# Counting a graph's edges beside four quads instead of ten, in the preparation of a six-layer GNN kernel

## The edit

With 120 edge columns in steps of 6, `STEPS` is 5: the first four quads carry five count steps each, where ten quads carried two each; `A_COUNT` falls from 5 to 2 and `A_MID`, the pair of quads after which the permutation loop starts, from 7 to 4. The permutation loop has four passes with two steps a quad (before: three passes with three), the last two pairs of quads come with none, and the last two permutation steps follow them. GpSimd issues 40 gathers, loads its seven registers, and issues the other 40; the wait for the node table's store moves to where the table is first read, and the wait for `tables_ready` to the first heavy step.

```diff
-        A_MID = NQ // 2 - 3
-        A_COUNT = EC // (4 * CB)
+        A_COUNT = 2
+        A_MID = A_COUNT + 2
+        STEPS = EC // (2 * A_COUNT * CB)
...
-            for c in range(NT):
+            def next_of(c):
                 pool.indirect_dma_start(
                     out=ntab[:, c, 8:8 + K], out_offset=None, in_=next_tab,
                     in_offset=bass.IndirectOffsetOnAxis(ap=first_i[:, c:c + 1], axis=0)).then_inc(next_loaded, 16)
+
+            for c in range(NT // 2):
+                next_of(c)
+            pool.wait_ge(quads_ready, 1)
+            qh, nh = first_heavy(pool)
+            qm, rounds_all = first_multi(pool)
+            general = is_general(pool)
+            rounds0 = pool.value_load(scal_i[0:1, 6:7], min_val=0, max_val=K - 1)
+            plain_quads = pool.value_load(scal_i[0:1, 7:8], min_val=0, max_val=NQ - 1)
+            for c in range(NT // 2, NT):
+                next_of(c)
...
-            pool.wait_ge(tab_stored, 16)
             pool.wait_ge(zero_rows, 16 * L)
-            pool.wait_ge(quads_ready, 1)
-            qh, nh = first_heavy(pool)
-            qm, rounds_all = first_multi(pool)
-            general = is_general(pool)
...
             def stage_table(h):
+                pool.wait_ge(tab_stored, 16)
...
-            rounds0 = pool.value_load(scal_i[0:1, 6:7], min_val=0, max_val=K - 1)
-            plain_quads = pool.value_load(scal_i[0:1, 7:8], min_val=0, max_val=NQ - 1)
...
+                if l == 0:
+                    pool.wait_ge(tables_ready, 1)
+                    units_all = all_units(pool)
                 heavy_steps(l)
...
             def counts(i):
                 for b in range(2):
                     moments(i, b)
-                    count_step(4 * i + 2 * b, 0)
-                    scales(i, b)
-                    count_step(4 * i + 2 * b + 1, 1)
+                    for k in range(STEPS * (2 * i + b), STEPS * (2 * i + b + 1)):
+                        count_step(k, k % 2)
+                        if k % STEPS == 0:
+                            scales(i, b)
...
-            with dve.Fori(1, A_COUNT) as i:
+            for i in range(1, A_COUNT):
                 counts(i)
...
             for b in range(2):
                 perm_step(b, b)
-            with dve.Fori(0, NQ // 2 - A_MID) as i:
+            with dve.Fori(0, NQ // 2 - A_MID - 2) as i:
                 for b in range(2):
                     moments(A_MID + i, b)
-                    for k in range(3):
-                        perm_step(2 + 6 * i + 3 * b + k, (b + k) % 2)
-                        if k == 0:
-                            scales(A_MID + i, b)
+                    perm_step(2 + 4 * i + 2 * b, 0)
+                    scales(A_MID + i, b)
+                    perm_step(3 + 4 * i + 2 * b, 1)
+            for i in range(NQ // 2 - 2, NQ // 2):
+                for b in range(2):
+                    moments(i, b)
+                    scales(i, b)
+            for b in range(2):
+                perm_step(NQ - 2 + b, b)
```

More of the change, by code:

```diff
@@ L60, in build_gnn @@
         N_CONSTS = 12
-        A_MID = NQ // 2 - 3
-        A_COUNT = EC // (4 * CB)
-        assert EC % (4 * CB) == 0 and A_COUNT + 2 == A_MID and NQ - 2 == 6 * (NQ // 2 - A_MID)
+        A_COUNT = 2
+        A_MID = A_COUNT + 2
+        STEPS = EC // (2 * A_COUNT * CB)
+        assert EC == 2 * A_COUNT * CB * STEPS and NQ == 4 + 4 * (NQ // 2 - A_MID - 2)
         diff_i = sb("diff_i", [P, P], I32)
@@ L568, in _ @@
                 pool.wait_ge(edges_back, 16)
-            pool.wait_ge(tables_ready, 1)
-            units_all = all_units(pool)
+                pool.wait_ge(tables_ready, 1)
             def stage_table(h):
+                pool.wait_ge(tab_stored, 16)
                 nc.gpsimd.tensor_copy(tstage[:, :], pos_node_i[:, ds(within(QUAD * (qh + h), 0, NT), QUAD)]
```

## What the kernel has to compute

```python
h = relu(layernorm(x))                      # both norms over the 512 features
cnt = segment_sum(1, dst); inv = 1 / max(cnt, 1)
y = h
for i in range(3):
    agg = segment_sum(y[src], dst) * inv
    t = agg @ W_l[i].T + y @ W_r[i].T + b[i]
    y = relu(layernorm(t) * ln_g[i] + ln_b[i]) + y
x = x + y
h = relu(layernorm(x))
for l in range(3):
    neigh = segment_sum(h[src], dst) * inv
    h = h @ Ws_self[l] + neigh @ Ws_neigh[l] + bs[l]
    if l != 2:
        h = relu(h)
return x + h
```

## The kernel as it stood

| | |
|---|---|
| median of 3 runs | 2614.0 us (2611.24 to 2615.02) |
| profiled execution | 2612.05 us, span 2610.0 us |
| PE busy | 2293.1 us, 88% |
| DVE busy | 1674.8 us, 64% |
| ACT busy | 1198.1 us, 46% |
| POOL busy | 1028.4 us, 39% |

### Its profile

How to read it: one execution, slowest core, us unless ns; L and a number is a source line. 1 busy time by engine, 2 the same in 40 slices (tenths; PEclk the granted TensorE clock), 3 DMA queues, 4 the chain that set the end, 5 groups by cost and what they waited for, 6 DMA issues and landing times.

```text
span 2610.0 us, 49790 instructions
## 1 busy us (share of the span) xinstructions
PE 2293.1 (88%) x11146; PEld 1861.1 (71%) x11147; DVE 1674.8 (64%) x3240; ACT 1198.1 (46%) x2510; POOL 1028.4 (39%) x1217
## 2 busy tenths in 40 slices
PE   1152999999899998888999799999899999899998
PEld 1151777787787887666788678888688888677786
DVE  6881898577898777888777644444444444655454
ACT  3440555444665554888777533333333333212222
POOL 0185675665644321485654310311400310373533
PEclk9965999999999999999999899999999999999999
DMA  7751675443755542899888664643754644696653
GB/s 257 267 186 55 183 196 146 122 127 111 208 172 153 138 134 93 220 291 272 227 212 202 181 209 164 158 135 104 191 185 150 160 120 113 205 300 208 171 163 108
DMA packets 215586, 456.64 MB, mean 175 GB/s; under 512 B 29919, under 2 KB 31575, under 8 KB 210402
## 3 DMA queue, kind: packets, MB, share of 16 engines
q1 hardware_dynamic: 153042, 310.02, 35.2%
q0 software_dynamic: 62480, 145.96, 25.5%
HBM read 287.44 MB, written 168.92 MB: 175 GB/s over the span
## 4 chain that ended last, share of the span: by engine, by line
PE 62%; issue 9%; DVE 8%; DMA 7%; POOL 5%; ACT 4%; POOLq 1%; SPq 1%; DVEq 1%; ACTq 0%
PE bank L1071 18%; PE bank L1073 18%; PE bank L1072 18%; PE bank L1038 6%; POOL ntab L509 3%; DMA X<-h 3%; PE bank L1064 3%; DVE work L1717 2%; DVE work L1759 1%; DVE work L1722 1%; DMA X<-in_x 1%; DVE xlo L1706 1%; DMA X<-h,gstage 1%; ACT work L1229 1%; ACT work L1239 1%
## 5 line engine op out<-in xcount | busy, mean ns | idle before, releaser
L1071 PE MATMUL bank<-W,xhi 128*128 128x512 f32 x1920 | 808.6, 421 | 5.6 <-DVE xlo L1706 5.6
L1072 PE MATMUL bank<-W,xhi 128*128 128x512 f32 x1920 | 764.4, 398 | 0.0
L1073 PE MATMUL bank<-W,xlo 128*128 128x512 f32 x1920 | 764.0, 398 | 0.0
L1200 ACT CAST xhi<-bank 128x512 fp32r<-128x512 f32 x480 | 281.2, 586 | 731.5 <-PE bank L1038 726.7
L1759 DVE TENSOR_TENSOR work<-bank,bias 128x512 f32<-128x512 f32 x480 | 331.2, 690 | 396.3 <-PE bank L1073 389.3
L1706 DVE TENSOR_TENSOR xlo<-bank,xhi 128x512 fp32r<-128x512 f32 x480 | 330.2, 688 | 227.0 <-ACT xhi L1200 223.5
L664 POOL DMA_INDIRECT G<-h,stage_i x192 | 211.1, 1100 | 643.0 <-DVE V L1793 579.8
L1073 PEld LDWEIGHTS bank<-W,xlo 128*128 128x128 f32 x1920 | 365.1, 190 | 88.3
L1071 PEld LDWEIGHTS bank<-W,xhi 128*128 128x128 f32 x1920 | 366.3, 191 | 75.7 <-DVE xlo L1706 6.7
L1072 PEld LDWEIGHTS bank<-W,xhi 128*128 128x128 f32 x1920 | 367.1, 191 | 65.6
L1038 PE MATMUL bank<-ident,X 128*128 128x128 f32 x1920 | 294.2, 276 | 127.9 <-DMA X<-h,gstage 58.5
(11 more groups left out here) (248 smaller groups left out, 2828.4 us busy)
## 6 DMA issues: line engine op xcount, KB each, us to landing
h<-OUT SPq DMA_DIRECT2D x400, 256.0 KB, 3.8
X<-h SPq DMA_DIRECT2D x400, 256.0 KB, 3.9
x<-Y SPq DMA_DIRECT2D x80, 256.0 KB
XR<-x SPq DMA_DIRECT2D x80, 256.0 KB, 2.8
X<-in_x SPq DMA_DIRECT2D x10, 1024.0 KB
XR<-in_x SPq DMA_DIRECT2D x10, 1024.0 KB
h<-G SPq DMA_DIRECT2D x10, 1024.0 KB, 4.8
h<-OUT SPq DMA_DIRECT2D x10, 1024.0 KB, 4.8
```

What stands on the lines that cost most here:

```text
L1071: mm(h, hi[:, c, :], W[:, w, c, :], start=first and c == 0, stop=False, skip_group_check=True)
L1072: mm(h, hi[:, c, :], W[:, w + 1, c, :], start=False, stop=False, skip_group_check=True)
L1073: last = mm(h, lo[:, c, :], W[:, w, c, :], start=False, stop=final and c == KC - 1, skip_group_check=True)
L1200: nc.scalar.copy(xhi[:, j % 2, :, :].rearrange("p c k -> p (c k)"), psT[j % 2][:, :]).then_inc(xhi_ready, 1)
```

## Timing with the edit

New time over old: 0.9870, so faster.

The change takes the kernel from 2612.6 to 2580.55 us (medians of four runs each; 2607.4 to 2615.0 before, 2572.8 to 2581.3 after). The ratio is 0.9870, 95% interval 0.9851 to 0.9888: 32 us faster. The forecast was 2584 us, with 2573 to 2596 for 8 in 10.

What follows compares the result with a forecast made beforehand. The serial prelude before layer 0 was held to bound the kernel, GpSimd's track being longest; about 30 of 33 us saved before the gathers should arrive: 2614 - 30 = 2584 us, 8 in 10 between 2573 and 2596.

Steps and rivals of the forecast that it cites:

- GpSimd is the longer track by over 25 us: Before layer 0's X gather: X gather at 248.44 us, VectorE's permutation ready at 204.95, so GpSimd's track is longer.
- Counting beside four quads lets the gathers start near 84 us: Head of the run: counting ends near 70 instead of near 102 us, ranking takes about 14, then gathers start.
- The gathers end near 206 us, four of them for register loads: GpSimd: eighty gathers at 1.45 to 1.5 us, plus about 4 us of register loads, end near 206.
- the load term: GpSimd's register loads among the gathers: forecast to add about 4 us before the gathers end.
- VectorE's track ends nearly level, at 212 to 216 us: VectorE before layer 0: three more pairs of quads behind ranking, about 15 us each, less 33 us saved before it.
- The layers behind shift whole: After the X gather: about 30 of the 33 us arrive and all layers move earlier by that, 2614 - 30 = 2584.
- The strongest way to be slower: Permutation and last stores follow the gathers, gathers slow to 1.9 us: X gather after 250, time about 2620 us.

## Looking back

### Why the prediction was right, and which of its steps were not

**The main cause, shown.** The kernel is faster because GpSimd's 80 gathers of the neighbour lists start at 77.5 instead of 116.8 us. This brings the first gather of h0's rows for layer 0 (the X gather) from 248.44 to 211.30 us and TensorE's first transpose of layer 0, which reads these rows, from 251.95 to 216.17 us. What follows takes about the same time. Seven kernels bear this out. Beside the kernels before and changed they are: the kernel before with only GpSimd's program changed (register loads among the gathers, two waits moved); the changed kernel with GpSimd's program as before; the changed kernel with one wait that holds GpSimd's first gather to 95 or to 115 us; and the changed kernel with three permutation steps a quad in three pairs of quads, in place of two in four pairs:

| kernel | gathers start | X gather | first transpose | median time | time less first transpose |
|---|---|---|---|---|---|
| before | 116.83 | 248.44 | 251.95 | 2613.1 | 2361.1 |
| before, GpSimd's program changed | 115.23 | 239.67 | 243.26 | 2604.3 | 2361.0 |
| changed, gathers held to 115 us | 115.32 | 232.32 | 235.74 | 2597.0 | 2361.3 |
| changed, gathers held to 95 us | 95.37 | 220.59 | 224.02 | 2587.4 | 2363.4 |
| changed, GpSimd's program as before | 76.80 | 218.07 | 221.50 | 2583.2 | 2361.7 |
| changed | 77.46 | 211.30 | 216.17 | 2580.6 | 2364.4 |
| changed, three permutation steps | 76.80 | 209.92 | 214.42 | 2574.3 | 2359.9 |

The time of the kernel before is here the median of the eleven runs that stood beside the experiments. The last column is a median less a moment of one profiled execution, and stays within 4.5 us while the times spread over 39. With the profiled execution's own time in place of the median it reads from 2355.4 to 2365.1 us, so a difference of a few us between two rows of the table is not to be explained.

The 32 us come apart like this. With the gathers held to 115 us and VectorE's program as changed, 16.5 us were given back. GpSimd's changed program alone was worth 8.8 us in the kernel before. The 7.2 us between those two kernels (2604.3 and 2597.0) are no matter of the start, which is the same within 0.1 us: they are the time by which the gathers lengthen when they run beside VectorE's preparation of the weights (80 gathers busy for 89.9 against 82.3 us). The kernels before and changed both pay that, as counting, weights and gathers moved forward together. VectorE's changed program alone saved 29.9 us and GpSimd's alone 8.8; together they saved 32, not 38.7. Once the gathers start early the X gather waits for the last quad's store, and TensorE for VectorE, so GpSimd's changed program brings the first transpose forward by only 5.3 us there against 8.7 in the kernel before; the other 3 us are within what two rows of the table can differ by.

**"GpSimd is the longer track by over 25 us": right.** With VectorE's counting untouched and only GpSimd's end shortened, the kernel gained 8.8 us at once; the permutation, ready at 203.2 us there, lay 36 us ahead of the X gather.

**Counting beside four quads lets the gathers start near 84 us: the mechanism right, the size 6.5 us too cautious.** A count step was priced at 2.25 us, the sum of its three instructions' durations; these overlap a little, and ten of them came every 2.01 us. A quad took 3.2 us beside its steps instead of 4, the ranking 12.9 us instead of 14, and the load landed 1 us sooner. The start came 39.4 us earlier: some 19 of them for six quads that now come behind the ranking, 12 for six count steps that fit in before the load lands, 5.5 for VectorE's waits for the loads of the quads beside which it counted, and 2 for the load and the ranking.

**The gathers end near 206 us, four of them for register loads: the load term was wrong.** The last was issued at 193.21 us. The pitch was as forecast (1.465 us against 1.45 to 1.5), but the seven register loads among the gathers cost nothing: the gap where they lie is 0.31 us, as between any two gathers. Behind the store of the table, where they stood before, they and the waits beside them had cost 7.1 of the 10.35 us from that store to the X gather; with only GpSimd's program changed 3.2 us were left. From the last gather to the store of the table 9 us were allowed, and it took 10.7 (8.0 before), as the wait for the gathers' landing grew from 1.5 to 3.9 us.

**VectorE's track ends nearly level, at 212 to 216 us: nearly level is right, the order wrong.** The permutation was ready at 207.64 us and the last quad's store issued at 204.54. The sum let GpSimd's own work set the X gather, at 218 us. The table's store was issued at 203.87, and GpSimd then waited 5.5 us for the last quad's store; the X gather came at 211.30. The wait for the last store is the new bound of the X gather (second line; the waits of the kernel after: who waited for whom, us in total, times, longest):

```profile
PE bank L1045 <- DVEq L1709: 8.6, 1, 8.6
...
POOL gstage L611 <- DMA h<-OUT: 5.5, 1, 5.5
```

The first line is a step that the prediction left out altogether: TensorE's first transpose did not follow the X gather by 3.5 us, as before, but by 4.9, since VectorE still had the biases and its registers ahead of its signal. By GpSimd's own work alone (203.87 us, 3.2 more to the X gather, 3.5 more to the transpose) the transpose could have come at 210.6 us, an estimate: these two waits cost 5.6 us.

**The layers behind shift whole: nearly, with some luck in the sum.** The X gather was forecast 30 us earlier and came 37.1 us earlier; 35.8 us were left at the first transpose and 32.1 in the medians (30.8 between the two profiled executions, 2612.05 and 2581.22 us). In those two the row stores of the layers, counted from the first transpose, lie mostly within 2 us of each other up to 1300 us, then drift to 2.9 us at 1690 and 4.9 at the end; no run shows why, and medians of a few runs do not settle so little. So the errors partly cancelled: 6.5 us in the gathers' start and 4 in the loads made the sum too late; the longer wait for the landing, the waits for the last store and for VectorE, and what was lost behind them made it too early, and it came out 3.4 us from the measured 2580.55.

**The strongest way to be slower did not come.** It wanted gathers at 1.9 us beside VectorE; they took 1.16 us each on average plus gaps of 0.30, and the last quad's store had landed by 210 us, not beyond 250.

### What to carry to other kernels

When two engines prepare in parallel and one waits for a result of the other, move the work that makes this result into the stretch where its engine idles, and leave the rest behind it: no work went away here, and 32 us did. Before adding up such a gain, walk the second track to its end and past it, to the last signal that the main engine needs; here it took over once the first transpose had come 36 us earlier. And test a claim that "only the start matters" by holding the start alone: it showed a second effect, worth 7 us, that no sum had.

### What the runs showed of the hardware

GpSimd's gathers lengthen beside particular VectorE instructions. In the timeline of the kernel after:

```profile
95.23 2.29 DVE L1537 TENSOR_TENSOR wraw<-wraw 128x2048 f32<-128x2048 f32 x1
95.31 3.02 POOL L510 DMA_INDIRECT ntab<-next_tab,first_i  x1 [0.30 <-issue]
...
103.81 1.88 DVE L1552 TENSOR_TENSOR W<-work,W 128x512 fp32r<-128x512 f32 x3
103.92 3.19 POOL L510 DMA_INDIRECT ntab<-next_tab,first_i  x1 [0.30 <-issue]
...
108.78 6.40 POOL L510 DMA_INDIRECT ntab<-next_tab,first_i  x1 [0.30 <-issue]
109.06 1.89 DVE L1552 TENSOR_TENSOR W<-work,W 128x512 fp32r<-128x512 f32 x3
...
113.88 0.48 DVE L1567 TENSOR_TENSOR perm_oh<-perm_oh,nid 128x320 f32<-128x320 f32 x1
```

A gather that takes 0.95 us elsewhere takes 3.02, 3.19 and 6.40 us here: 9.8 us more for three. The same three (3.00, 3.20 and 6.41 us) stand in the kernel before, beside the same instructions at 134.7 to 148.2 us, and with the gathers held until these instructions were over (first gather at 115 us) no gather took more than 1.9 us. Their ends tell what they waited for. The third gather ends at 115.18 us, 0.82 us after the end of the last row above, where a run of VectorE's TENSOR_TENSORs that began at 109.06 us ends (114.36). The other two end 0.81 and 0.82 us after such an instruction. Of the 60 gathers of 1.4 us or more in the seven kernels of this case 59 end 0.80 to 0.83 us after the end of a TENSOR_TENSOR; the one that does not is the first gather of the kernel that held them to 95 us (2.48 us). The Trainium skill's "SBUF — State Buffer", section "Who interferes with whom", says that a VectorE instruction with two SBUF inputs contends with a GpSimd instruction that reads SBUF; the first two pairs, where VectorE's instruction started 0.1 us earlier, agree. The third gather started 0.3 us before the first of its TENSOR_TENSORs, while VectorE ran a TENSOR_SCALAR, and was held all the same. That the gathers end with these instructions is measured; that a shared way to SBUF is the reason is not shown by any run here.

Register loads on GpSimd between two indirect transfers are invisible: moved among the gathers in the kernel before, seven of them left the gap at 0.31 us and the stretch from the first gather to the table arithmetic at 115.6 us, as it was without them.
